# Unread matrix products in the gaps of TensorE, in a kernel of attention, retention and two expert layers

## The edit

A function `keep_clock(n)` multiplies the identity with half of the value weights (128 x 128 by 128 x 512, float32) n times into bank 7, and nothing reads the result. It is called between existing groups of TensorE instructions at the projection's end, in the first attention step, and from the end of the first expert layer into the first batch of the retention. It has no wait of its own and signals nothing.

```diff
+        def keep_clock(n):
+
+            for _ in range(n):
+                nc.tensor.matmul(bank[7][:, :], ident, wv[:, 0:512], start=True, stop=True)
+
         def proj_pe(pe):
...
                 project(b + 1)
                 turn_max(b - 1)
                 turn_bonus(b)
+            keep_clock(6)
             turn_max(B - 2)
+            keep_clock(4)
             turn_bonus(B - 1)
+            keep_clock(1)
             turn_max(B - 1)
+            keep_clock(2)
...
             pe.wait_ge(S["loads_late"], 7 * 16)
             turn(te, 0)
+            keep_clock(1)
             scores(pe, te, 0, 0)
             scores(pe, te, 0, 1)
             for s in range(STEPS):
...
                     turn(te, s + 1)
+                if s == 0:
+                    keep_clock(2)
                 average(pe, te, s, 0, (0, 1))
...
                     r_average_pe(pe, te, b, n, t)
                     if not final:
                         if t == 0:
+                            if first:
+                                keep_clock(6)
                             r_turn_pe(pe, te, b + 1)
...
             last.then_inc(S["r_turned"], 1)
+            keep_clock(14)
             r_turn_pe(pe, te, 0)
             for part in range(4):
+                keep_clock(1)
                 r_project_pe(pe, te, 0, part)
+            keep_clock(1)
             r_score_pe(pe, te, 0, 0, 0)
```

## The program it belongs to

```python
x = x + attn_a(layernorm(x), ...)   # 16 heads, head width 4, values 64 wide, causal softmax
x = x + ffn(layernorm(x), ...)      # 8 experts, each token goes to 2, and one shared expert
x = x + attn_b(layernorm(x), ...)   # retention: 16 heads of 8, decaying causal mask, group norm
x = x + ffn(layernorm(x), ...)      # the same expert layer again

# attn_a
Q = normalize(split(x @ W_q.T)); K = normalize(split(x @ W_k.T)); V = split(x @ W_v.T)
scores = einsum('bqhd,bkhd->bhqk', normalize(Q @ W_nudge), K) * SCALE + k_bonus
attn = softmax(where(causal, -inf, scores)); return (attn @ V) @ W_out.T
# attn_b
scores = (Q @ K.T) / sqrt(8) * gamma ** (t - s) * (s <= t)
y = group_norm(scores @ V); return y @ Wo.T
```

## Where the time went without the edit

| | before |
|---|---|
| median of 3 runs | 718.41 us (714.82 to 719.66) |
| the profiled execution | 717.96 us, span 716.1 us |
| TensorE matmul busy | 552.6 us (77%) |
| VectorE, ScalarE, GpSimd busy | 414.2, 295.5, 361.6 us |
| chain that ended last | PE 48%, DVE 12%, issue 11%, POOL 8%, POOLq 8%, ACT 6% |

### One profiled run, no edit

One profiled execution on the slowest core, in us unless ns is written; L12 is line 12 of the kernel. 1 busy time (PEld: TensorE's weight loads), 2 busy tenths in 40 slices (PEclk: granted clock), 3 DMA queues, 4 the chain that ended last, 5 costly groups with the idle time before them and its releaser, 6 DMA issues.

```text
span 716.1 us, 13853 instructions
## 1 busy us (share of the span) xinstructions
PE 552.6 (77%) x3796; PEld 357.0 (50%) x3797; DVE 414.2 (58%) x1232; ACT 295.5 (41%) x797; POOL 361.6 (51%) x567
## 2 busy tenths in 40 slices
PE   0866628999999988998859996458788777489990
PEld 0423213555554445454549886135445555288880
DVE  5566764667768667767545553356456663345543
ACT  1577724444444333532325554125324314245550
POOL 6255656566665665764444556122214166635561
PEclk9989958999999999999989999569869695989995
DMA  8999100000000000000012221300000001122226
GB/s 290 382 378 379 68 1 1 1 1 1 1 2 1 8 12 8 13 9 16 31 44 76 80 74 54 115 0 2 1 1 1 2 31 41 49 68 80 75 63 187
DMA packets 40357, 47.42 MB, mean 66 GB/s; under 512 B 4464, under 2 KB 27632, under 8 KB 40048
## 3 DMA queue, kind: packets, MB, share of 16 engines
q1 hardware_dynamic: 35696, 37.30, 15.9%
q0 software_dynamic: 4608, 9.48, 3.9%
HBM read 16.16 MB, written 30.60 MB: 65 GB/s over the span
## 4 chain that ended last, share of the span: by engine, by line
PE 48%; DVE 12%; issue 11%; POOL 8%; POOLq 8%; ACT 6%; DMA 3%; DVEq 2%; SPq 1%; ACTq 0%
PE bank L1222 12%; PE bank L799 8%; PE bank L1230 5%; ACT probs L875 4%; PE bank L788 3%; POOL slot_rows L462 3%; PE bank L811 2%; PE bank L1584 2%; PE bank L821 2%; PE bank L1214 2%; PE bank L1568 2%; POOL probs L907 1%; POOLq L668 1%; POOLq L911 1%; PE bank L1597 1%
## 5 line engine op out<-in xcount | busy, mean ns | idle before, releaser
L875 ACT ACTIVATE probs<-bank 128x512 f32<-128x512 f32 (+1 forms) x192 | 87.1, 528 | 135.1 <-PE bank L788 133.0
L1143 POOL DMA_INDIRECT results<-big,homes x80 | 76.4, 955 | 76.3 <-ACT big L1285 75.7
L907 POOL TENSOR_SCALAR_AFFINE_SELECT probs<-probs 128x128 f32<-128x128 f32 (+1 forms) x192 | 60.7, 340 | 68.4 <-ACT probs L875 68.1
L1222 PE MATMUL bank<-big,probs 128*128 128x128 f32 x640 | 93.5, 291 | 1.4
L799 PE MATMUL bank<-probs,big 128*64 128x256 f32 (+3 forms) x512 | 86.0, 459 | 11.1 <-POOL probs L907 11.0
L1222 PEld LDWEIGHTS bank<-big,probs 128*128 128x128 f32 x640 | 80.6, 198 | 10.9 <-issue 6.7
L912 POOL TENSOR_TENSOR first_two<-probs 128x384 f32<-128x384 f32 x64 | 64.2, 1002 | 17.2 <-issue 15.3
L1277 ACT ACTIVATE big<-bank 128x256 f32<-128x256 f32 x80 | 30.7, 383 | 70.5 <-PE bank L1222 70.0
L799 PEld LDWEIGHTS bank<-probs,big 128*64 128x64 f32 x512 | 31.7, 138 | 46.0 <-issue 25.2
L1304 DVE COPY homes<-big 128x1 int32 (+1 forms) x80 | 12.3, 154 | 68.7 <-PE bank L1214 68.7
L1517 POOL TENSOR_SCALAR_AFFINE_SELECT big<-big 128x512 f32<-128x512 f32 x32 | 20.0, 650 | 61.5 <-ACT big L1695 61.4
(11 more groups left out here) (233 smaller groups left out, 1094.9 us busy)
## 6 DMA issues: line engine op xcount, KB each, us to landing
slot_rows<-blank SPq DMA_DIRECT2D x2, 9804.0 KB, 43.8
big<-slot_rows SPq DMA_DIRECT2D x80, 64.5 KB
qks<-results SPq DMA_DIRECT2D x16, 256.0 KB, 4.5
wff<-in_ffn_in SPq DMA_DIRECT2D x1, 2304.0 KB, 13.0
results<-big,homes POOLq DMA_INDIRECT x80
wfo<-in_ffn_out SPq DMA_DIRECT2D x1, 1152.0 KB, 13.3
x<-in_x_in SPq DMA_DIRECT2D x4, 256.0 KB, 3.6
out<-x SPq DMA_DIRECT2D x4, 256.0 KB, 2.7
```

What stands on the lines that cost most here:

```text
L875: se.activation(probs[:, g, 512 * c:512 * c + WIDTH[c]], SB[c][:, 0:WIDTH[c]], ACT.Exp).then_inc(S["expd"], 1)
L907: last = ge.affine_select(out=blk, in_=blk, compare_op=ALU.is_ge, fill=0.0, base=0, pattern=[[0, n], [1, P]] if n > 1 else [[1, P]], chann ...
L1143: nc.gpsimd.indirect_dma_start(yg[f][:, :], bass.IndirectOffsetOnAxis(homes[:, j:j + 1], 0), ys[:, j % NB, :], None).then_inc(stored_y[j % ...
L1222: last = te.matmul(MID[k][:, c * P:(c + 1) * P], wst[:, k, c * P:(c + 1) * P], xT[:, k, :], start=True, stop=True)
```

## Measured

The edit saved 1.4% of the run time.

| | before | after |
|---|---|---|
| median | 719.03 us (714.82 to 719.83, 4 runs) | 708.09 us (705.08 to 711.01, 4 runs) |
| ratio | | 0.9862, 95% interval 0.9825 to 0.9899 |
| the profiled execution | 717.96 us, span 716.1 us | 711.01 us, span 709.1 us |
| TensorE matmul busy | 552.6 us (77%) | 576.3 us (81%) |

A forecast was written before the change was run, and what follows sets the result against it. The prediction took the kernel to be bound by a chain alternating between TensorE, at a low clock, and short VectorE, ScalarE and GpSimd steps. Savings of 0.6 + 2.4 + 5 + 1.6 = 9.6 us, 9 kept, gave 709.4 us, range 705 to 714.

The forecast's parts named there:

- The low clock lies on the path that sets the end: Projection's end, first attention step, fetch: granted clock 0.51 and 0.50, and all savings lie serially on the chain of waits.
- The products fit into the gaps: Fourteen products take about 12.5 us in 12.95 us; six 5.4 us in 6.0 and 5.9 us; two 1.8 us in 1.3 us.
- Each of the five single products ahead of the retention's projections and first scores overruns its gap by 0.1 us, 0.5 us together: After the fetch: single products of 0.9 us in gaps of 0.7 to 0.85 us, so 0.5 us of overrun is subtracted.
- The four projections save 1.05 us each: Retention's first projections after the fetch: 1.05 us saved on each of four, 4.2 us together.
- The sum: Projection's end 0.6 us, first attention step 2.4 us, after the fetch 5 and 1.6 us: 9.6 us, of which 9 kept.
- The strongest way to the other side: Clock falls anyway: fourteen products end some 16 us late, others add 5 us, about 735 us; slower by over 1%: 0.04.

## Review

### Why the prediction was right

The forecast was 709.4 us in a range of 705 to 714; 708.09 us was measured. The main cause is TensorE's clock. The unread products work TensorE through the pauses in which it used to idle, so that the work behind them runs at 2.4 GHz and not at 1.2 GHz: the granted clock from 450 to 460 us, around the fetch ahead of the retention, went from 0.50 to 1.00, from 90 to 108 us, at the projection's end, from 0.51 to 0.96, and the retention's first projections from 2.07 to 1.12 us each. The same products in the same places, cut from 512 to 32 columns so that TensorE idled again (9.84 us ahead of the retention; granted clock 0.54 from 450 to 460 us), gave 719.72 us against 718.14 us before, a ratio of 1.0028 (0.9991 to 1.0064): without the work in the gaps there is no gain.

The Trainium skill, page "TensorE: Matmul & The Clock Gate", Part 1, section "What's actually happening", says that "the default state is throttled, and activity releases the throttle". The granted clocks of 0.50 after the pauses and 1.00 with products in them agree.

Point by point:

- **The low clock lies on the path that sets the end.** Right. With only the products around the fetch (fourteen, five single ones and six) the kernel took 709.85 us against 718.14 us before (ratio 0.9902), with only those of the projection's end and first attention step 714.33 us (0.9953). The ratios multiply to 0.9855, and the whole change measured 0.9862: the stages are serial, and each keeps what it saves.
- **The products fit into the gaps.** Right for those that the forecast priced as long ones. The fourteen ahead of the retention's first transposes took 12.18 us and ended 0.74 us before the wait that bounds them was over; six at the projection's end ended 0.76 us before theirs, the two of the first attention step 0.18 us. The four at the projection's end (3.70 us) had no term in the sum, and they overran: the transposes behind them started 0.56 us after the GpSimd copy that they read had ended. The stage still came out 0.8 us shorter.
- **Each of the five single products ahead of the retention's projections and first scores overruns its gap by 0.1 us, 0.5 us together.** Wrong in its distribution and too low in sum. The four ahead of the projections cost nothing (rounds of 1.97, 1.91 and 1.94 us with them, 1.98, 1.91 and 1.94 us in the run without the five). The fifth, ahead of the first scores, stands where TensorE had no wait: it delays those scores by 0.86 us, of which 0.56 us last to the next batch. The forecast had put it into a gap like the others; the timeline before showed the scores with no idle time ahead of them.
- **The four projections save 1.05 us each.** A little too much: a round went from 2.92, 2.86 and 2.86 us to 1.97, 1.91 and 1.94 us, 0.94 us each.
- **The sum.** Forecast 9.6 us; in the traces 0.8 us at the projection's end (0.6 forecast), 2.3 us in the first attention step (2.4), and at the fetch 6.0 us (6.6), together 9.1 us. The 0.6 us missing at the fetch are mainly the fifth single product and the projections. The 2.3 us are measured against one execution before: from the last value products to the third attention transposes the five traces with the products took 36.93 to 37.54 us, the three without them or with narrow ones 40.06, 42.33 and 40.08 us. The ratio gives 9.9 us of 719.03 us (7.3 to 12.6 us by its interval).
- **The strongest way to the other side**, that the clock falls in spite of the products and each then takes 2.07 us, did not happen: the granted clock stayed at 1.00 from 445 to 490 us. (By its own terms, 16 and 5 us on top of 718.41 us, it comes to 739 us and not to the 735 us forecast.)

Not each product is needed. Without the five single ones the kernel took 708.24 us in one run, and the first scores came 0.86 us sooner. With the five and the six (ahead of the next batch's transposes) but not the fourteen, it took 711.52 us in one run, with the kernel before at 715.69 us beside it; the clock came back within the first projection, and of the 5.8 us saved between the first transposes and the second projection of the next batch 4.0 us stayed. With the fourteen as the only ones around the fetch it took 711.69 us in one run beside the same 715.69 us: the scores behind a later pause of 5.87 us took 2.09 us again, and 2.0 us were lost. So the fourteen and the single ones partly do the same work, and the six do work of their own.

Part of the difference between medians is not settled: 10.9 us between medians against 9.1 us in the touched stretches lies inside the interval. Executions differ by some microseconds in stretches that nobody touched; the profiled one of the kernel after had lost 2.5 us to the one of before ahead of the first new product.

### What to carry to other kernels

Where short work of TensorE follows a pause and sits in a serial chain, compare the same instruction's duration there and in a busy stage; a factor of two (2.07 us for 1.12 us here) with a granted clock of 0.50 can be bought back by unread products that fill the pause and end just ahead of the wait. Price a filler by the idle time shown ahead of the instruction behind it: where a wait of VectorE or ScalarE runs anyway it is free (0 us for four products here), where none stands it costs its whole length (0.86 us). The idle time that the trace shows was a slightly low measure here: single products of 0.87 us cost nothing in gaps shown as 0.69 to 0.85 us. Find out which fillers matter by leaving groups out, since two of them can do the same work.

### What the runs showed of the hardware that was not expected

- Pauses that do not lose the upper clock can keep the lower one from rising. With the upper clock in hand, pauses of 0.69 to 0.85 us between projections of 1.12 to 1.16 us did not lose it; after a pause of 12.95 us and at the lower level, the same pauses between projections of 2.07 us left the clock at 0.50 through all four projections. So did pauses of 0.42 to 0.59 us, with products of 32 columns in them. When single products of 512 columns filled them, the clock came back within the first projection.
- When the clock comes back is not fixed by the program. With the same instructions in the first attention step, the averages at 114.8 us were quick (0.87 us) in one execution, and those at 120.5 us were still slow (2.85 us, against 1.72 us) in another; the stretch lasted 40.06 and 42.33 us. The Trainium skill, page "TensorE: Matmul & The Clock Gate", Part 1, section "What's actually happening", says that the window in which the chip watches TensorE does not restart with the kernel, and that the point of transition therefore varies by about half a microsecond either way from run to run. These two executions agree that it varies, but by some 8 us; no run here shows why.
